# A second bank of 14 slots for the gathered rows of a graph layer, used by odd iterations

### Which function is being tuned?

```python
# x: (6250, 128) f32; src, dst: (106250,) i32, dst sorted; edge_type, node_type in 0..2
src_rows = x[edge_src]
parts = [relu(x)]
for t in range(3):
    msg = relu(src_rows @ W_e[t].T + b_e[t])
    msg = where((edge_type == t)[:, None], msg, 0)
    parts.append(segment_sum(msg, edge_dst, num_segments=6250))
agg = concatenate(parts, axis=1)
updated = zeros((6250, 128))
for t in range(3):
    o = agg @ W_n[t].T + b_n[t]
    updated = where((node_type == t)[:, None], o, updated)
h = updated + x
out = layernorm(x + h)
```

### What does the change do?

The three edge lists that the setup has read are free once the last unit of the setup has been copied. In their columns a second bank of 14 slots is laid; even iterations gather into the first bank and odd ones into the second. The semaphores of the arrivals are doubled, one set for each bank. GpSimd waits before an iteration's group for the sums of that group two iterations back, no longer one, and once, before iteration 1, for the last setup copy. One of the lists gets all 128 partitions, and a piece of scratch that lay in it (`spread`) moves to another tensor.

```diff
-        typ_raw = sb("typ_raw", [HR, R], I32)
+        typ_wide = sb("typ_raw", [P, R], I32)
+        typ_raw = typ_wide[0:HR, :]
...
-        spread = typ_f[:, 0:2 * SHIFTED].rearrange("p (a n) -> p a n", a=2)
+        spread = loop_f[:, 6 * LISTED:6 * LISTED + 2 * SHIFTED].rearrange("p (a n) -> p a n", a=2)
...
+        odd_slots = [words(whole, first + c * D, D).bitcast(F32)
+                     for whole, first, n in ((typ_wide, 0, 8), (src_wide, 4 * P, 4), (dst_wide, 2 * T * P, 2))
+                     for c in range(n)]
...
-        gathered = [sem(f"gathered{g}") for g in range(NG)]
+        gathered = [[sem(f"gathered{a}{g}") for g in range(NG)] for a in range(2)]
...
+        def slot(j, column):
+            return odd_slots[column] if j % 2 else msg[:, column, :]
...
             for j in range(NI):
+                if j == 1:
+                    pool.wait_ge(setup_copied, len(UNITS))
                 for g in range(NG):
-                    if j > 0:
-                        pool.wait_ge(group_summed, NG * (j - 1) + g + 1)
+                    if j > 1:
+                        pool.wait_ge(group_summed, NG * (j - 2) + g + 1)
                     for column in range(FIRST_COLUMN[g], FIRST_COLUMN[g] + SLOTS[g]):
                         last = j == NI - 1 and column == CHUNKS - 1
-                        gather(column, idx_t[:, j, column:column + 1], last_gathered if last else gathered[g])
+                        gather(slot(j, column), idx_t[:, j, column:column + 1],
+                               last_gathered if last else gathered[j % 2][g])
...
-                    ins = pe.matmul(sums_bank(nth), msg[:, column, :], hot[:, column, :],
+                    ins = pe.matmul(sums_bank(nth), slot(j, column), hot[:, column, :],
                                     start=(c == 0), stop=(c == n - 1))
...
-                    pe.wait_ge(gathered[g], SLOTS[g] * 16 * j + (SLOTS[g] - 1 if ending else SLOTS[g]) * 16)
-                    sum_group(nth, g, ending)
+                    pe.wait_ge(gathered[j % 2][g], SLOTS[g] * 16 * (j // 2) + (SLOTS[g] - 1 if ending else SLOTS[g]) * 16)
+                    sum_group(j, nth, g, ending)
```

More of the change, by code:

```diff
@@ L279, in build @@
         dtypes = words(dst_wide, 0, 2 * T * P).bitcast(BF16).rearrange("p (a c) -> p a c", a=2)
+        odd_slots = [words(whole, first + c * D, D).bitcast(F32)
+                     for whole, first, n in ((typ_wide, 0, 8), (src_wide, 4 * P, 4), (dst_wide, 2 * T * P, 2))
+                     for c in range(n)]
+        assert len(odd_slots) == CHUNKS and 6 * LISTED + 2 * SHIFTED <= R
         donehot = [words(whole, 0, SET_NODES).rearrange("p (k i e) -> p k i e", k=DT, i=2)
@@ L616, in _, with gather @@
                                         ).then_inc(x_gathered, 16)
-            def gather(slot, rows, signal):
-                pool.indirect_dma_start(msg[:, slot, :], None, table, bass.IndirectOffsetOnAxis(ap=rows, axis=0)
+            def gather(dest, rows, signal):
+                pool.indirect_dma_start(dest, None, table, bass.IndirectOffsetOnAxis(ap=rows, axis=0)
                                         ).then_inc(signal, 16)
@@ L643, in _ @@
                     hold(pool)
-                    gather(0, gidx[:, 0:1], gen_gathered)
+                    gather(msg[:, 0, :], gidx[:, 0:1], gen_gathered)
         @block.scalar
@@ L1508, in early_sum, with sum_group @@
                 ins.then_inc(e_summed, 1)
-            def sum_group(nth, g, ending=False):
+            def sum_group(j, nth, g, ending=False):
                 n = SLOTS[g]
```

### What does the profiler show before the change?

The page is one execution under the profiler, slowest core; times in us unless marked ns, Lnnn a source line. Parts: engine busy times, 40 slices in busy tenths (PEclk is TensorE's granted clock), DMA queues, the critical chain, the costliest instruction groups (busy, mean ns, idle before and its releaser), DMA issues. The chain is left out here.

```text
span 1076.0 us, 13097 instructions
## 1 busy us (share of the span) xinstructions
PE 771.1 (72%) x4200; PEld 611.8 (57%) x4200; DVE 683.5 (64%) x1539; ACT 149.6 (14%) x397; POOL 671.4 (62%) x718
## 2 busy tenths in 40 slices
PE   5574267777778778777676686888787786778866
PEld 3242156666666566566555565666566565566654
DVE  7997866666555656656566565656656654465645
ACT  2264101101101101100110110011011001111101
POOL 7776655666566666665666665666666666665660
PEclk9697578978898998998999988989888978898898
DMA  7476312422222223223223223223223233132320
GB/s 219 135 256 190 81 50 60 86 72 67 78 80 75 71 77 85 72 70 89 71 70 93 74 67 91 71 67 96 72 67 108 71 105 90 45 93 70 87 57 16
DMA packets 65777, 94.03 MB, mean 87 GB/s; under 512 B 16497, under 2 KB 49233, under 8 KB 65711
## 3 DMA queue, kind: packets, MB, share of 16 engines
q0 software_dynamic: 22432, 45.99, 17.2%
q1 hardware_dynamic: 40577, 43.14, 13.0%
q10 hardware_dynamic: 2702, 4.08, 1.3%
HBM read 80.23 MB, written 12.92 MB: 87 GB/s over the span
## 5 line engine op out<-in xcount | busy, mean ns | idle before, releaser
L619 POOL DMA_INDIRECT tab<-message_table,idx_t x630 | 594.3, 943 | 353.0 <-issue 170.4
L1116 DVE TENSOR_TENSOR work<-key_t,ps 128x378 f32<-128x378 f32 (+1 forms) x180 | 109.5, 610 | 253.1 <-remote 133.0
L1516 PE MATMUL ps<-work,tab 128*128 128x126 f32 x1260 | 197.4, 304 | 35.4 <-DVE acc L1125 20.6
L1516 PEld LDWEIGHTS ps<-work,tab 128*128 128x128 f32 x1260 | 183.3, 219 | 50.3 <-DVE acc L1125 25.5
L1546 PE MATMUL ps<-we_t,order_f 128*128 128x128 f32 x540 | 115.4, 368 | 123.2 <-DVE order_f L1204 84.1
L1546 PEld LDWEIGHTS ps<-we_t,order_f 128*128 128x128 f32 x540 | 93.3, 255 | 135.6 <-DVE order_f L1204 88.8
L1595 PE MATMUL ps<-wn_t,stage 128*128 128x384 f32 x294 | 104.6, 493 | 0.0
L1204 DVE TENSOR_TENSOR order_f<-ps,dst_raw 128x768 f32<-128x768 f32 x45 | 43.1, 957 | 71.7 <-remote 56.7
L615 POOL DMA_INDIRECT xg<-in_x,esrc_t x67 | 71.0, 1060 | 23.9 <-issue 17.7
L1595 PEld LDWEIGHTS ps<-wn_t,stage 128*128 128x128 f32 x294 | 56.3, 193 | 39.7 <-issue 3.1
L747 ACT ACTIVATE dense_f<-ps 128x256 f32<-128x256 f32 x45 | 17.2, 383 | 432.7 <-PE ps L1548 228.8
(11 more groups left out here) (231 smaller groups left out, 952.2 us busy)
## 6 DMA issues: line engine op xcount, KB each, us to landing
tab<-message_table,idx_t POOLq DMA_INDIRECT x630
message_table<-tab SPq DMA_DIRECT2D x24, 384.0 KB
dst_raw<-dense_types SPq DMA_DIRECT2D x45, 192.0 KB
wn_raw<-message_table SPq DMA_DIRECT2D x22, 384.0 KB
src_wide<-dense_lists SPq DMA_DIRECT2D x45, 128.0 KB
xg<-in_x SPq DMA_DIRECT2D x11, 256.0 KB
work<-in_x ACTq DMA_DIRECT2D x10, 256.0 KB
out<-xg SPq DMA_DIRECT2D x10, 256.0 KB
```

Of the source, the lines that this page charges most:

```text
L619: pool.indirect_dma_start(msg[:, slot, :], None, table, bass.IndirectOffsetOnAxis(ap=rows, axis=0)).then_inc(signal, 16)
L1116: dve.tensor_tensor(hot[:, first:first + n, :].rearrange("p c (t w) -> p c t w", w=WIN), keys.broadcast_to((P, n, T, WIN)), iota_win.rearr ...
L1516: ins = pe.matmul(sums_bank(nth), msg[:, column, :], hot[:, column, :], start=(c == 0), stop=(c == n - 1))
```

### How long did it take before?

| what | us |
|---|---|
| time without the profiler, median of 3 (lowest, highest) | 922.21 (917.96, 922.77) |
| profiled execution, its own time: span from first to last instruction | 1076.0 |
| PE busy | 771.1 |
| VectorE (DVE) busy | 683.5 |
| GpSimd (POOL) busy | 671.4 |
| ScalarE (ACT) busy | 149.6 |

### What was predicted before the run?

The prediction took GpSimd's gathers to be close to bounding the timed runs: 107 + 765 + 27 = 899 us without waits, leaving 23 us of the 922 us median. Half of that won gave 911 us, range 888 to 926.

### Faster or slower?

New time over old: 0.9834, so faster.

| kernel | median us | lowest to highest | ratio to before, 95% interval |
|---|---|---|---|
| before | 922.49 (4 runs) | 917.96 to 924.69 | 1 |
| changed | 905.87 (4 runs) | 904.56 to 906.48 | 0.9834 [0.9808, 0.9861] |

The change makes the kernel 16.6 us faster. So from here on the kernel before is read from a second profile of it, whose span is 921.6 us.

A forecast was written before the change was run, and what follows sets the result against it.

The forecast's parts named there:

- GpSimd must be close to its limit in the timed runs: Loop of 45 iterations: timed runs are 154 us shorter than the profile, so GpSimd's 630 gathers nearly fill them.
- A launch that never lets GpSimd wait: Whole launch: 107 us ahead of the first gather, 765 us of gathers and issue, 27 us behind: 899 us.
- the 23 us of waits: GpSimd's waits for slots, left between 899 us and the median of 922.21 us, if rates hold without the profiler.
- the stop at the start: GpSimd waits until iteration 0 has been summed; the change removes this part of the 23 us of waits.
- stalls of TensorE in the loop: GpSimd's waits behind TensorE stalls, part of the 23 us, are bridged by a whole iteration of rows in store.
- The stall that was taken as the example: At 654.93 us in the profile: VectorE had idled 6.39 us, TensorE 6.95 us, GpSimd 2.66 us for late slots.
- half is won: Whole launch: TensorE's and VectorE's own needs stay, so 11 us of the 23 us go, giving 911 us.
- Gathers that run ahead: They hit SyncE's loads for VectorE's dense edges: 22 x 0.4 = 9 us, 931 us; slower by over 0.5%: 0.15.

### Why was the prediction right about the direction and short on the size?

The main cause of the outcome: in the kernel before, GpSimd, whose gathers pace most of the launch at 1.25 us each, stood idle 18.7 us in the first five iterations because slots were not yet summed, and the second bank removes all of it. By the timelines the sums were late because VectorE was still at leftovers of the setup: the longest such wait of TensorE for it took 8.54 us. Both banks with GpSimd waiting for the sums of two iterations back in iterations 0 to 11, and of one back behind them, took 905.33 us, the same as the whole change (905.87 us); two back only from iteration 12 on took 922.43 us, the same as the kernel before (922.49 us).

- *GpSimd must be close to its limit in the timed runs, though the profile shows TensorE and VectorE pacing.* Right. That TensorE and VectorE set the pace all through held for that one launch of 1076.0 us alone; in a launch of 921.6 us TensorE waited 77.5 us for gathered rows in 75 waits, instead of once. That the median was shorter than the span by 154 us was the hint, and the price of all gathers back to back showed that the median left little room.
- *A launch that never lets GpSimd wait takes 107 + 765 + 27 = 899 us.* Near the 904.7 us span of the changed kernel, but by luck, as its terms erred both ways: measured there were 100.7 us ahead of the first gather, 785.7 us from the first to the last start, and 18.3 us behind. The 765 us were mis-sized because only idle time named "issue" was added to the work; the 0.30 us of issue stands ahead of gathers that were also released by another engine, so it belongs to all 630. The 6 us too many in front and the 8 us too many behind were those of the launch of 1076.0 us. By the same luck the 23 us of waits that this left came near the measured 18.7 us.
- *The change removes the stop at the start, until iteration 0 has been summed.* Right: the stop of 7.49 us that ends at 134.84 us is gone. After the start TensorE catches up: in the changed kernel, while rows lay ready and the granted clock was 1.00, an iteration took TensorE 15.3 us (the dense matmuls of neighbouring iterations start at 198.93 and 214.25 us), against 14 x 1.249 = 17.5 us of gathers. From there on slots are free before GpSimd comes to them, with one bank or two.
- *It also bridges stalls of TensorE in the loop.* This step held for the first iterations only and failed for the rest. The five other stops, 11.5 us beyond issue, stand in iterations 2 to 4, where TensorE's sums came late as well, and the change removes them too. After 193.80 us no stall of TensorE holds GpSimd in a launch of 921.6 us, and waiting two iterations back from iteration 12 on earned nothing (922.43 us). The stall that was taken as the example, in the middle of the loop, belonged to the launch of 1076.0 us.
- *Of the 23 us between these 899 us and the median of 922, half is won, so 911 us.* Mis-sized: 16.6 us of the 922.49 were won, 905.87 us. All 18.7 us of stops went, not half of them; 3.1 us came back at the end, where the changed kernel needs 18.3 us behind the last gather's start and not 15.2 us, as TensorE, which waits for rows no more after 775.45 us, is the later one there.
- *Gathers that run ahead could collide with SyncE's loads and make it slower.* Not seen: the idle time of VectorE ahead of its step on the dense edges that needs these loads is laid to TensorE in both kernels and did not grow, 67.6 us before and 67.8 us after; and a gather lands 2.5 us after its issue in both.

The Trainium skill, page "DMA: Bandwidth & Descriptors", section "SWDGE vs HWDGE vs iDMA", says that a DMA issued from GpSimd has its descriptors computed by software on that engine. The traces agree with a cost of issue that is the engine's own: in the changed kernel the median is 944 ns for each of the four destination tensors. The same page, section "Anatomy of one DMA — SWDGE (gpsimd) path", fits such a DMA as about 2.0 us plus its bytes at 436 GB/s, which as an estimate gives 2.15 us for 64 KB; the measured median to landing is 2.5 us, and the measurement decides.

### What carries over to other kernels?

Before buying buffers, price the engine that fills them working without a pause, and compare that with the timed median, not with the span of one profile: here 786 us of gathers plus front and tail nearly filled the launch of 922 us, so a second bank could win only the pauses. The deeper buffer paid here because the consumer fell behind for a while and was faster than the gathers once it ran freely (15.3 us an iteration against 17.5 us); its worth was the one-time lag at the start, and the iterations behind it added nothing. A split of the looser wait by iteration number, first part alone and rest alone, tells such a start from a steady loss with two kernels.

### What was unexpected of the hardware?

The start is slow for TensorE in another way as well. Stretches of the kernel before in its second profile (PE, PEld, DVE, ACT and POOL busy us with their instructions, granted clock, DMA share, GB/s):

```profile
100.00:120.00 20.00, 3.33 (x15) 3.33 (x16) 19.24 (x43) 0.00 (x0) 15.14 (x16) 0.50 0.20 53
...
158.00:168.00 10.00, 8.72 (x33) 7.54 (x34) 5.60 (x14) 1.25 (x4) 2.82 (x3) 0.50 0.25 60
...
200.00:300.00 100.00, 86.98 (x568) 71.65 (x566) 80.31 (x180) 13.58 (x43) 75.59 (x80) 1.00 0.36 97
```

From 158 to 168 us, just where the second long stop builds up, the granted clock is 0.50, the level of 1.2 GHz, after TensorE had idled 3.42 us for VectorE; six matmuls of the dense edges took 1.65 us there, and 0.94 us in later iterations at full clock. The dense matmuls and the group of sums behind them (L1546 to L1516) add up to 7.2 us by their rows there, and the same steps to 4.1 us at a granted clock of 1.00, so by this estimate the clock makes some 3 us of the 7.0 us stop; no run tried it alone. And GpSimd kept its step of 1.249 us through all 630 gathers of the changed kernel: none took more than 1.07 us or had more than 0.34 us of idle time ahead of it.
